# Rows of B split in two portions, one of them from SBUF, with no pair sums in the second chunk and eight zero tasks

### What is the reference?

```
xz = xn @ W_in;  xi, z = split(xz)                  # 128 -> 2 x 256
xc = silu(causal_conv4(xi) + conv_b)
dt_lo, Bm, Cm = split(xc @ W_xp, [8, 24])           # 8, 16 and 16 rows
delta = softplus(dt_lo @ W_dt + dt_bias)
A = -exp(A_log)
# for each token t, with 256 channels d and 16 states n
h = h * exp(delta_t[..., None] * A) + (delta_t * xc_t)[..., None] * Bm_t[:, None, :]
y_t = einsum('bdn,bn->bd', h, Cm_t)
y = (y + xc * D_skip) * silu(z)
x1 = x + layernorm(y @ W_out + layernorm(x))
# experts: the two best of 8, here computed for all 8 and weighted (zero for the other six)
f = sum_e softmax(top2(xf @ W_router + b))_e * (relu(xf @ W1[e] + b1[e]) @ W2[e] + b2[e])
out = x1 + layernorm(f)
```

### What was edited?

`split_xdbl(1)` copies all 128 rows of the result for chunks 1 to 3 to SBUF (before, 48 rows), and splits only the 128 columns of chunk 1 from the bank. A new task `split_late` splits the 256 columns of chunks 2 and 3 from the copy; it stands directly behind `split_xdbl` in VectorE's table. Chunk 2's first fill waits for it. The second chunk has no pair sums (five before), and eight zero tasks are made (six before). The orders of all four engines are new. The tables also list `later_input` and `split_b1`, which no code reads.

```diff
@@ -21,92 +21,92 @@
 JOINT = 4
-KEEP = 6
-PAIRED = [[0, 0, 0, 0, 0, 0, 0, 0],
-          [1, 0, 1, 0, 1, 1, 1, 0],
-          [0, 1, 0, 1, 1, 0, 1, 0],
-          [1, 1, 0, 0, 1, 0, 0, 0]]
+KEEP = 8
+PAIRED = [[0]*8,[0]*8,[0,1,0,1,1,0,1,0],[1,1,0,0,1,0,0,0]]
 
 TENSOR = {
...
-    'time_steps': [21],
-    'turn_later': [26],
-    'keep': [32, 33, 34, 36, 37, 38, 39, 40, 41, 47, 48, 49],
-    'skip': [7, 43, 84, 146],
    'x_dbl': [18],
+    'time_steps': [20],
+    'keep': [23, 28, 29, 32, 38, 39, 41, 42, 43, 45, 46, 47],
+    'skip': [6, 37, 87, 139],
...
-    'turn_y': [29, 83, 136, 189],
-    'project_out': [30, 86, 139, 192],
-    'turn_f': [42, 99, 152, 201],
+    'turn_y': [33, 81, 135, 186],
+    'project_out': [34, 86, 138, 189],
+    'turn_f': [44, 100, 152, 199],
...
 VECTOR = {
-    'split_xdbl': [21],
-    'copy_later': [118],
-    'drive': [0, 1, 6, 8, 11, 15, 16, 22, 25, 26, 27, 34, 40, 43, 44, 51, 52, 58, 60, 65, 74, 79, 82, 84, 91, 98,
+    'split_xdbl': [22],
+    'split_late': [23],
+    'later_input': [56, 81],
+    'copy_later': [139],
+    'drive': [0, 1, 4, 8, 12, 13, 18, 20, 26, 27, 28, 36, 37, 46, 47, 48, 57, 60, 63, 65, 76, 83, 88, 89, 95, 99,
...
 GPSIMD = {
...
+    'split_b1': [81],
...
@@ -192,7 +192,7 @@
         xc = sb("xc", [P, NH, T])
         gz = sb("gz", [P, NCH, DI])
         xd = sb("xd", [XR, 2, T], F32R)
-        xdc = sb("xdc", [C_ROW + NST, T])
+        xdc = sb("xdc", [XR, T])
         delta = sb("delta", [P, NH, T])
         du = sb("du", [P, NH, T])
         st, mv = sb("st", [P, NCH, 6]), sb("mv", [P, NCH, 2])
@@ -842,7 +842,7 @@
                     last.then_inc(tensor_driven, 1)
                 else:
                     if p == 0:
-                        if c < 2:
+                        if c < 3:
                             pe.wait_ge(xd_ready, c + 1)
                         if c == 0:
                             pe.wait_ge(pick_made, 1)
@@ -1073,16 +1073,23 @@
             def split_xdbl(g):
                 n = P if g == 0 else REST
                 dve.wait_ge(xd_filled, g + 1)
-                dve.tensor_copy(xdc[:, group(g)], work[0:C_ROW + NST, 0:n]).then_inc(xdc_ready, 1)
+                dve.tensor_copy(xdc[:, group(g)], work[0:XR, 0:n]).then_inc(xdc_ready, 1)
                 dve.wait_ge(parity_made, 1)
+                split_rows(g, span(g), work[0:XR, 0:P], work[LOW_ROW:XR, 0:P])
+
+            def split_rows(g, columns, rows_in, low_in):
                 for s in range(2):
-                    dve.tensor_scalar(xd[:, s, group(g)], work[0:XR, 0:n], parity[:, s:s + 1], None, ALU.mult).then_inc(xd_high, 1)
+                    dve.tensor_scalar(xd[:, s, columns], rows_in, parity[:, s:s + 1], None, ALU.mult).then_inc(xd_high, 1)
                 for s in range(2):
                     dve.wait_ge(xd_high, 2 * g + s + 1)
-                    low = xd[LOW_ROW:XR, s, group(g)]
-                    last = dve.scalar_tensor_tensor(out=low, in0=work[LOW_ROW:XR, 0:n], scalar=parity[LOW_ROW:XR, s:s + 1],
+                    low = xd[LOW_ROW:XR, s, columns]
+                    last = dve.scalar_tensor_tensor(out=low, in0=low_in, scalar=parity[LOW_ROW:XR, s:s + 1],
                                                     in1=low.bitcast(F32), op0=ALU.mult, op1=ALU.subtract)
                 last.then_inc(xd_ready, 1)
+
+            def split_late():
+                dve.wait_ge(xdc_ready, 2)
+                split_rows(2, slice(2 * P, T), xdc[:, 2 * P:T], xdc[LOW_ROW:XR, 2 * P:T])
 
             def first_step_input():
                 for h in range(NH):
@@ -1235,6 +1242,8 @@
             for at in steps(VECTOR):
                 for g in due(VECTOR["split_xdbl"], at):
                     split_xdbl(g + 1)
+                for k in due(VECTOR["split_late"], at):
+                    split_late()
                 for k in due(VECTOR["copy_later"], at):
                     if driven(1):
                         copy_later()
```

More of the change, by code:

```diff
@@ L23 @@
 JOINT = 4
-KEEP = 6
-PAIRED = [[0, 0, 0, 0, 0, 0, 0, 0],
[3 rows of a table removed]
+KEEP = 8
+PAIRED = [[0]*8,[0]*8,[0,1,0,1,1,0,1,0],[1,1,0,0,1,0,0,0]]
 TENSOR = {
[L31 to L34, removed]
+    'fill_drive': [0, 1, 2, 4, 8, 9, 11, 15, 24, 25, 27, 35, 36, 49, 54, 55, 68, 70, 72, 78, 91, 92, 95, 107, 114,
+                   125, 129, 134, 140, 146, 162, 164],
+    'conv_in': [3, 5, 12, 16],
+    'gate_in': [10, 19],
     'x_dbl': [18],
-    'time_steps': [21],
+    'time_steps': [20],
     'turn_later': [26],
-    'keep': [32, 33, 34, 36, 37, 38, 39, 40, 41, 47, 48, 49],
-    'skip': [7, 43, 84, 146],
-    'sum_states': [8, 10, 11, 16, 17, 25, 27, 28, 44, 53, 58, 59, 70, 71, 79, 80, 89, 95, 98, 110, 112, 124, 130,
-                   131, 147, 154, 156, 176, 177, 180, 184, 186],
-    'turn_y': [29, 83, 136, 189],
-    'project_out': [30, 86, 139, 192],
-    'turn_f': [42, 99, 152, 201],
-    'router': [45, 102, 155, 204],
-    'turn_weights': [64, 120, 170, 217],
-    'output_biases': [68, 123, 173, 220],
[6 rows of a table removed]
+    'keep': [23, 28, 29, 32, 38, 39, 41, 42, 43, 45, 46, 47],
+    'skip': [6, 37, 87, 139],
+    'sum_states': [7, 13, 14, 17, 21, 22, 30, 31, 40, 48, 51, 59, 66, 71, 76, 77, 89, 96, 97, 104, 120, 128, 130,
+                   131, 151, 155, 169, 170, 178, 179, 180, 183],
+    'turn_y': [33, 81, 135, 186],
+    'project_out': [34, 86, 138, 189],
+    'turn_f': [44, 100, 152, 199],
+    'router': [50, 103, 156, 202],
+    'turn_weights': [63, 117, 173, 214],
+    'output_biases': [67, 122, 177, 222],
[6 rows of a table added]
                239, 240],
@@ L56 @@
 SCALAR = {
-    'decay': [0, 1, 2, 3, 4, 5, 6, 7, 8, 9, 10, 11, 12, 13, 14, 15, 22, 24, 25, 26, 29, 30, 31, 33, 34, 36, 37, 38,
-              40, 41, 42, 50, 51, 53, 54, 58, 59, 60, 61, 62, 64, 69, 71, 73, 76, 79, 80, 85, 89, 93, 96, 97, 99,
-              100, 103, 104, 114, 115, 116, 117, 122, 123, 130, 131],
+    'decay': [0, 1, 2, 3, 4, 5, 6, 7, 8, 9, 10, 11, 12, 13, 14, 15, 24, 25, 26, 27, 29, 30, 31, 32, 34, 35, 36, 38,
+              39, 41, 42, 43, 44, 50, 51, 53, 56, 58, 60, 61, 62, 65, 66, 70, 71, 72, 76, 78, 79, 85, 94, 97, 98,
+              100, 101, 102, 104, 107, 108, 116, 117, 123, 124, 129],
     'silu': [16, 17],
@@ L62 @@
     'step_size': [20, 21],
[L63 to L73, removed]
@@ L74 @@
-    'deviation_o': [137, 144, 157, 168],
+    'first_decay': [22, 23, 59],
+    'turn_y': [28, 69, 103, 135],
+    'deviation_out': [33, 73, 109, 137],
+    'deviation_in': [37, 77, 112, 140],
+    'turn_f': [40, 80, 115, 143],
+    'route_exps': [45, 86, 121, 147],
+    'turn_weights': [54, 92, 130, 153],
+    'begin_sum': [57, 95, 132, 154],
+    'relu': [46, 47, 48, 49, 52, 55, 63, 64, 67, 68, 74, 75, 81, 82, 83, 84, 87, 88, 89, 90, 91, 93, 96, 99, 105,
+             106, 110, 111, 113, 114, 118, 119, 120, 122, 125, 126, 127, 128, 131, 133, 134, 136, 138, 139, 141, 142,
+             144, 145, 146, 148, 149, 150, 151, 155, 158, 159, 160, 161, 162, 163, 164, 165, 166, 167],
@@ L75 @@
+    'deviation_o': [152, 156, 157, 168],
 }
 VECTOR = {
-    'split_xdbl': [21],
-    'copy_later': [118],
-    'drive': [0, 1, 6, 8, 11, 15, 16, 22, 25, 26, 27, 34, 40, 43, 44, 51, 52, 58, 60, 65, 74, 79, 82, 84, 91, 98,
[L80 to L94, removed]
+    'split_xdbl': [22],
@@ new lines @@
+    'split_late': [23],
+    'later_input': [56, 81],
+    'copy_later': [139],
+    'drive': [0, 1, 4, 8, 12, 13, 18, 20, 26, 27, 28, 36, 37, 46, 47, 48, 57, 60, 63, 65, 76, 83, 88, 89, 95, 99,
+              101, 111, 113, 117, 125, 126],
+    'add_carry': [2, 3, 6, 9, 14, 16, 19, 24, 29, 30, 31, 38, 42, 49, 50, 52, 59, 66, 67, 69, 78, 85, 91, 94, 97,
+                  104, 105, 114, 119, 120, 129, 130],
+    'scan': [5, 7, 10, 11, 15, 17, 21, 25, 33, 34, 40, 43, 44, 53, 54, 55, 61, 70, 71, 74, 80, 87, 93, 96, 100, 106,
+             108, 118, 123, 127, 132, 133],
@@ L95 @@
+    'gate': [32, 64, 102, 135],
+    'residual': [35, 73, 109, 138],
+    'add_input': [39, 75, 112, 141],
+    'experts_input': [41, 79, 115, 142],
+    'top_two': [45, 84, 122, 145],
+    'softmax': [51, 90, 128, 148],
+    'add_expert': [58, 62, 68, 72, 77, 82, 86, 92, 98, 103, 107, 110, 116, 121, 124, 131, 134, 136, 137, 140, 143,
+                   144, 149, 150, 152, 153, 154, 156, 157, 158, 160, 162],
+    'output_stats': [146, 147, 151, 163],
+    'output': [155, 159, 161, 164],
 }
 GPSIMD = {
-    'diagonals': [4, 10, 13, 14, 22, 23, 24, 25, 26, 31, 32, 81, 85, 88, 91, 92],
@@ L98 @@
[L98 to L106, removed]
@@ L107 @@
-    'mask': [47, 72, 95, 108],
-    'weights': [50, 75, 99, 109],
-    'shift_input': [82, 93, 110, 112],
+    'split_b1': [81],
+    'diagonals': [12, 13, 35, 41, 42, 43, 47, 53, 54, 61, 66, 68, 80, 86, 109, 110],
+    'skip_term': [2, 15, 56, 84],
+    'step_input': [17, 21, 63],
+    'residual_input': [22, 39, 50, 52],
+    'carry': [20, 26, 44, 71, 74, 88],
```

(8 more changed lines are left out.)

### Where does the old version spend its time?

One profiled execution on the slowest core, in us unless ns is written; L12 is line 12 of the kernel. 1 busy time (PEld: TensorE's weight loads), 2 busy tenths in 40 slices (PEclk: granted clock), 3 DMA queues, 4 the chain that ended last, 5 costly groups with the idle time before them and its releaser, 6 DMA issues.

```text
span 124.5 us, 2614 instructions; the slowest of 8 cores (122.9 to 124.5 us)
## 1 busy us (share of the span) xinstructions
PE 110.0 (88%) x792; PEld 99.7 (80%) x792; DVE 95.0 (76%) x245; ACT 97.7 (78%) x335; POOL 77.7 (62%) x129
## 2 busy tenths in 40 slices
PE   5387999799488998989999999999998999999960
PEld 5175846665366897989999999999997999999960
DVE  3557689998967999999999998999998554313451
ACT  2576899995986999999999789979995348749721
POOL 5014939969598589999999899586976001630000
PEclk9999999999655799999999999999999999999999
DMA  3540198700499999803600000000000000000200
GB/s 84 133 149 0 14 173 271 268 1 8 88 268 232 315 228 309 252 7 95 242 0 11 0 0 0 0 5 0 0 0 5 0 0 5 0 5 0 63 0 21
DMA packets 6685, 10.12 MB, mean 81 GB/s; under 512 B 1560, under 2 KB 3216, under 8 KB 6672
## 3 DMA queue, kind: packets, MB, share of 16 engines
q1 hardware_dynamic: 6252, 9.83, 28.6%
q10 hardware_dynamic: 420, 0.14, 0.4%
HBM read 9.67 MB, written 0.29 MB: 80 GB/s over the span
## 4 chain that ended last, share of the span: by engine, by line
PE 69%; DVE 12%; ACT 5%; POOL 4%; issue 3%; DMA 3%; ACTq 1%; DVEq 0%; POOLq 0%
PE opsum L954 19%; PE hpsum L937 17%; PE ypsum L872 8%; DVE hst L1143 5%; PE hpsum L734 3%; PE ypsum L954 3%; PE vb L937 3%; DMA rows<-in_L_attn_ln_b 3%; POOL pring L509 3%; PE vb L849 3%; PE work L789 2%; ACT decays L624 2%; PE work L896 2%; DVE vb L1117 1%; PE work L894 1%
## 5 line engine op out<-in xcount | busy, mean ns | idle before, releaser
L509 POOL TENSOR_TENSOR pring<-hst,cb 128x512 f32<-128x512 f32 x32 | 40.7, 1276 | 6.7 <-DVE hst L1143 6.1
L624 ACT ACTIVATE decays<-delta,Amat 128x127 f32<-128x127 f32 x128 | 39.9, 394 | 0.0
L1143 DVE TENSOR_TENSOR_SCAN hst<-decays,vb 128x512 f32<-128x512 f32 x32 | 38.2, 1210 | 0.9 <-ACT decays L624 0.8
L672 ACT ACTIVATE hb<-hpsum,late_cols 128x128 f32<-128x128 f32 x112 | 32.3, 368 | 4.0 <-PE hpsum L937 3.7
L954 PE MATMUL opsum<-w,hb 128*128 128x128 f32 x224 | 31.4, 277 | 0.5 <-DVE acc L1198 0.5
L937 PE MATMUL hpsum<-xft,w 128*128 128x128 f32 x224 | 30.3, 276 | 0.0
L954 PEld LDWEIGHTS opsum<-w,hb 128*128 128x128 f32 x224 | 28.0, 192 | 1.0 <-DVE acc L1198 0.9
L937 PEld LDWEIGHTS hpsum<-xft,w 128*128 128x128 f32 x224 | 27.7, 192 | 0.0
L1117 DVE TENSOR_TENSOR vb<-du,vb 128x512 f32<-128x512 f32 x32 | 21.1, 681 | 0.2 <-PE vb L849 0.2
L872 PE MATMUL ypsum<-ident,pring 128*128 128x128 f32 x104 | 17.0, 292 | 1.1 <-POOL pring L509 0.6
L872 PEld LDWEIGHTS ypsum<-ident,pring 128*128 128x128 f32 x104 | 13.3, 151 | 2.3 <-POOL pring L509 0.9
(11 more groups left out here) (139 smaller groups left out, 151.0 us busy)
## 6 DMA issues: line engine op xcount, KB each, us to landing
cb<-c_dram SPq DMA_DIRECT2D x6, 512.0 KB, 6.5
w<-in_L_ffn_W SPq DMA_DIRECT2D x2, 1024.0 KB, 9.8
cb<-c_dram SPq DMA_DIRECT2D x4, 256.0 KB, 6.3
conv_raw<-in_L_attn_conv_w SPq DMA_DIRECT2D x1, 512.0 KB, 4.3
out_x<-xo SPq DMA_DIRECT2D x4, 64.0 KB, 1.6
xs<-in_L_attn_x SPq DMA_DIRECT2D x1, 192.0 KB, 4.0
win<-in_L_attn_W_in ACTq DMA_DIRECT2D x1, 128.0 KB, 2.9
wz<-in_L_attn_W_in SPq DMA_DIRECT2D x1, 128.0 KB, 4.3
```

Source lines behind the costliest of these rows:

```text
L509: pool.tensor_tensor(pring[:, i % RP, :, :, :], hst[:, 2 * p:2 * p + 2, :, :], cb[:, c % CBUF, 2 * p:2 * p + 2, :].unsqueeze(2).broadcast_ ...
L624: act.activation(decays[:, slot(c), n, h, 1:P], delta[:, h, c * P + 1:(c + 1) * P], ACT.Exp, scale=Amat[:, h, n:n + 1]).then_inc(exp_done, 1)
L672: last = act.activation(hb[:, i % HID, f, :], hidden_bank(c, e)[:, f * P:(f + 1) * P], ACT.Relu, bias=late_cols[:, B1C + u:B1C + u + 1])
L1143: dve.tensor_tensor_scan(hst[:, 2 * p:2 * p + 2, :, :].rearrange("p s h t -> p (s h t)"), decays[:, slot(c), 2 * p:2 * p + 2, :, :].rearra ...
```

### What were the times without the change?

| | before |
|---|---|
| time, median of 3 runs | 125.83 us (125.51 to 125.92) |
| profiled execution, its own time | 126.35 us |
| span of the slowest core (6) | 124.5 us |
| spans of all cores | 122.9 us (core 4) to 124.5 us (core 6) |
| granted TensorE clock, mean | 0.957 (core 6), 0.981 (core 4) |
| TensorE busy | 110.0 us, 792 matmuls |
| VectorE busy | 95.0 us |
| ScalarE busy | 97.7 us |
| GpSimd busy | 77.7 us |
| chain that ended last | PE 69%, DVE 12%, ACT 5%, POOL 4% |

### What happened to the run time?

Faster: a run takes 1.2% less time than it did.

| | before | after |
|---|---|---|
| time, median | 125.88 us (125.51 to 125.92, 4 runs) | 124.19 us (123.97 to 124.60, 4 runs) |
| ratio to before | 1 | 0.9876, 95% interval 0.9843 to 0.9909 |
| spans of the eight cores | 122.9 to 124.5 us | 121.3 to 122.2 us |
| mean granted TensorE clock of the cores | 0.956 to 0.981 | 0.993 to 1.000 |
| first layer-1 matmul, by core | 43.3 to 44.85 us | 43.1 to 43.9 us |

The kernel is 1.2% faster. The slowest core of the profiled execution gained 2.3 us, 0.9 of it ahead of the first layer-1 matmul and most of the rest behind it; the profiled execution of before was 0.5 us above its median.

A forecast was written before the change was run, and what follows sets the result against it. TensorE was taken to set the pace from about 45 to 120 us, VectorE and the first chunk's output path before that. Sum: 125.8 + 0.2 + 0.4 - 1.0 = 125.4 us, 8 times in 10 between 123.6 and 127.1 us.

The forecast's parts named there:

- pair sums' exchange: Second chunk: five pair sums leave, 0.9 us of waits back; ten more TensorE transposes cost 1.1 us; net +0.2 us.
- clock term: TensorE around the first chunk's output path: eight zero tasks, four moved ahead, and earlier release gain 1.0 us on slowest core.
- Split: VectorE's split of B's rows: second chunk's fill released about 1 us sooner, but four more fixed costs; counted +0.4 us.
- The other side: TensorE's clock falls anyway, transposes and VectorE work count in full: 126.9 us; slower by over 0.3% given 0.35.

### Why was the prediction right in direction and too small?

**The main cause.** The second chunk had two limits side by side, and the change removes both. One was TensorE: it waited so much from 30 us on (busy 2.07 of 4 us up to 34 us) that its granted clock fell to the lower level of 1.2 GHz (0.50 from 34 to 42 us on the slowest core), which held back the first chunk's output path. The other was GpSimd, which had to get through its products and five pair sums of 0.73 us each behind the transfer of C. On the kernel before, more zero matmuls in TensorE's idle time alone gave a ratio of 1.001, and no pair sums alone gave 1.0017; the two together gave 0.9893 (0.9861 to 0.9924), against 0.9876 (0.9843 to 0.9909) for the whole change.

**Time and direction.** Forecast was 125.4 us with a range of 123.6 to 127.1 us, a gain of 0.4 us; measured were 124.19 us, a gain of 1.7 us. The time lies in the range, which was 3.5 us wide, but the gain was about four times the forecast one. Three terms missed, and all three to the same side: the clock gave more than was counted, and the costs of the pair sums' exchange and of the split did not show. That the direction came out right rests on the clock term, the only gain in the sum.

**Clock: right mechanism, mis-sized.** The prediction gave 1.0 us to zero tasks moved ahead of the first chunk's output path. The clock did rise to 1.00 in that stretch on every core. Without the zero tasks the changed kernel took 126.2 us and fell back to the kernel before (ratio 1.0004), with a clock of 0.50 from 38 to 46 us on its slowest core: the term is 1.3%, 1.6 us, as long as the pair sums are gone, and nothing as long as they are there. The Trainium skill's page "TensorE: Matmul & The Clock Gate", section "HAM oscillation — how this bites in real kernels", describes an engine that waits between short bursts, is put back to half rate and starts its next burst slow; the trace agrees with its levels and with that order of events, here with waits for scans and for a gate in place of waits for transfers (on the slowest core a wait of 1.42 us for a scan up to 33.33 us, and a clock of 0.50 from 34 us on).

**Place, not number, of the zero tasks.** The prediction counted the move as part of the same term, and that was right. The same eight zero tasks at the places that the old order gives them, all behind the output projection, left the clock at 0.954 to 0.982, and the last ten of their matmuls (2.32 us) delayed the transpose that the experts wait for by over a microsecond (it began 1.5 us behind the end of its input `xf` rather than 0.35 us as before); together with the two other parts of the change that kernel took 127.7 us, 1.4% more than before.

**Pair sums: the step that failed.** The prediction took 0.9 us of waits off and added 1.1 us of transposes, a net loss of 0.2 us, and summed this with the other terms. Alone, on the kernel before, that is what was measured within the noise (ratio 1.0017, 0.9990 to 1.0044). But the terms don't add up. Once the clock holds, GpSimd sets the end. On the kernel before with more zero matmuls and the pair sums left in, the cores of one execution had spans of 121.9 to 124.4 us, in the order in which their first product of the second chunk began (37.31 to 40.00 us), late where C came late, and in the window of 46 to 50 us TensorE was busy 3.49 of 4 us on the earliest core and 2.47 on the latest. Taking them out there took the ratio from 1.001 to 0.9893, 1.2% or 1.5 us. In the changed kernel itself, putting them back cost 2.0%, about 2.5 us; its GpSimd order has put other work into that room, which is the likely reason and was not tried alone. The ten transposes, forecast at 1.1 us, cost nothing that shows. With the pair sums out and nothing else changed, eight of the ten stood behind the first layer-1 matmul, and from there to the end of TensorE's work it took 75.5 to 75.6 us, as before: they went into waits. In the changed kernel that stretch holds as many of the second chunk's transposes as before and takes 74.4 us.

**Split: a cost in the wrong place.** The prediction counted +0.4 us. VectorE's work on the split did grow by 0.44 us (0.60 + 0.63 + 0.61 + 0.89 = 2.73 us against 1.13 + 1.16 = 2.29 us), but with the split in one piece the kernel took 124.58 us, ratio 0.989, which can't be told from 0.9876. The step that failed is that this time stood on the path. The split in two does delay the scan behind it by 0.5 us (it starts 2.86 us behind the start of the split, against 2.35 us in one piece), but the drive that follows needs `du` from GpSimd and starts at the same time either way, 4.18 and 4.19 us behind the start of the split. The release of the second chunk's fill about 1 us sooner was not used either: TensorE was at other work, and that fill began 2.94 us behind the start of the split in both kernels.

**The other side.** The prediction also named a way to 126.9 us: the clock falls all the same, and ten transposes and 0.9 us more of VectorE work count in full. The clock did not fall. In the changed kernel VectorE's split grew by 0.44 us. With the same split on the old orders it did grow by 1.0 us (3.27 us on core 6), as the two multiplies from SBUF took 1.15 us there in place of 0.61.

**New orders.** Apart from the places of the zero tasks, no gain of theirs is shown: old orders with more zero tasks ahead and no pair sums came to 0.9893, and the intervals overlap. A difference of a few tenths of a per cent in either direction stays open. The two are not built alike: without the new orders the first layer-1 matmul comes at 42.2 to 43.1 us and TensorE's work ends 75.6 us later on most cores, with them it comes at 43.1 to 43.9 us and the rest takes 74.4 us.

### What carries over to other kernels?

Two limits that each hide the other show as no gain for either cure; when a change of several parts is judged, its terms must not simply be summed but each taken against the next limit, and an experiment that does one part alone can say "worth nothing" of a part that carries the gain. Here zero matmuls held the clock where they filled waits ahead of the stretch in which it fell; right ahead of a matmul that others wait for they were plain delay. The time is that of the slowest of eight cores, and with more zero matmuls alone this was the core with the latest transfer of C, so work behind a transfer can be worth shortening even where most cores have it in time.

### What did the runs show of the hardware that was not expected?

- The fall of the clock hits the cores differently in one and the same execution. Before, the mean clock was 0.956 to 0.981 and the first layer-1 matmul came between 43.3 and 44.85 us; with the clock held, it came between 43.1 and 43.9 us, and with more zero matmuls in the old order between 42.3 and 43.0 us.
- GpSimd's first product behind the transfer of C for the second chunk began at 37.31 us on one core and at 40.00 us on another of the same execution, where it had waited 2.19 us for the transfer. The weights of the experts are under way at the same time (DMA share 0.9 to 1.0 in the windows from 34 to 42 us). Whether C would come sooner if they were issued later was not tried.
- VectorE's two multiplies of 256 columns from SBUF took 0.61 us, as long as those of 128 columns from PSUM (0.60 us). The Trainium skill's page "VectorE: DVE Perf Modes", section "The perf-mode tier table (the rule you actually need)", gives `tensor_scalar` in float32 double rate from SBUF. Its section "Why PSUM operands drop a tier" gives single rate for float32 as soon as an operand is in PSUM. The trace agrees with both, as it does for the subtraction with two tensor inputs, which shows no such jump (0.89 us for two times 256 columns from SBUF, 0.63 us for two times 128 and 1.16 us for two times 384 from PSUM).
- The same two multiplies from SBUF took 0.81 to 1.15 us on all eight cores when the split in two ran on the old orders. There two products of GpSimd ran on into them: on core 6 the first multiply began at 29.37 us and took 0.89 us in place of 0.35, and GpSimd's products ended at 30.12 us. In the changed kernel GpSimd's product had ended 0.3 to 0.5 us before they began, on every core. That GpSimd's work held the multiply up is read from this coincidence; no run changed it alone.
